# The squares of a layernorm on ScalarE instead of VectorE, in a graph network kernel

### Which function is being tuned?

```python
def _layernorm(x, axis=-1, eps=1e-05):
    m = jnp.mean(x, axis=axis, keepdims=True)
    v = jnp.var(x, axis=axis, keepdims=True)
    return (x - m) / jnp.sqrt(v + eps)

h = relu(_layernorm(x)); x = x + L0(h)   # three times: gather rows, weigh, add up by destination
h = relu(_layernorm(x)); x = x + L1(h)   # two mean-aggregating layers with matmuls
h = relu(_layernorm(x)); x = x + L2(h)   # relu(h[src] + edge_attr), added up
h = relu(_layernorm(x)); x = x + L3(h)   # gather, weigh, add up
```

### What does the change do?

The product of the centred rows with themselves, two VectorE instructions of 128x448, becomes one ScalarE instruction of 128x896 with the function Square. VectorE raises a semaphore for it and waits for another before it sums the squares. The counts of VectorE's waits per block (`per`) go down by one for each layernorm.

```diff
+        xc_ready, sq_ready = sem("xc_ready"), sem("sq_ready")
...
             def root(base, i, per, j):
+                act.wait_ge(xc_ready, i * per + (base + j + 1))
+                nc.scalar.activation(sq[:, :], xc[:, :], ACT.Square).then_inc(sq_ready, 1)
                 act.wait_ge(var_ready, i * per + (base + j + 1))
                 nc.scalar.activation(sd[:, :], var[:, :], ACT.Sqrt, bias=lneps[:, :], scale=1.0 / F).then_inc(sd_ready, 1)
...
                 halves(xc3, xv, bc(mean[:, :], F), ALU.subtract)
-                halves(sq3, xc3, xc3, ALU.mult)
+                dve.sem_inc(xc_ready, 1)
+                dve.wait_ge(sq_ready, i * per + (base + j + 1))
                 V.tensor_reduce(var[:, :], sq3, axis=AX.X, op=ALU.add).then_inc(var_ready, 1)
...
-            per = {0: 44, 1: 7, 2: 7, 3: 29, 4: 17, 5: 23, 6: 29, 7: 12}
+            per = {0: 43, 1: 7, 2: 7, 3: 26, 4: 16, 5: 21, 6: 26, 7: 11}
```

More of the change, by code:

```diff
@@ L206, in gnn_kernel @@
         dn_dma, dn_in, dn_done, dn_out = sem("dn_dma"), sem("dn_in"), sem("dn_done"), sem("dn_out")
-        var_ready, sd_ready = sem("var_ready"), sem("sd_ready")
+        var_ready, sd_ready, xc_ready, sq_ready = sem("var_ready"), sem("sd_ready"), sem("xc_ready"), sem("sq_ready")
         ah_ready, tp_ready, aht_ready, m1_ready, h1t_ready, m2_free = (
```

### What does the profiler show before the change?

How to read it: one execution, slowest core, us unless ns; L and a number is a source line. 1 busy time by engine, 2 the same in 40 slices (tenths; PEclk the granted TensorE clock), 3 DMA queues, 4 the chain that set the end, 5 groups by cost and what they waited for, 6 DMA issues and landing times. The chain is left out here.

```text
span 5752.3 us, 44720 instructions
## 1 busy us (share of the span) xinstructions
PE 2250.0 (39%) x10655; PEld 1866.2 (32%) x10655; DVE 2984.0 (52%) x5918; ACT 782.4 (14%) x1610; POOL 4192.0 (73%) x3563
## 2 busy tenths in 40 slices
PE   5553546453776534766602223333233322220000
PEld 3332545452765534655501222222122212210000
DVE  8776564643333313333207886555466668884331
ACT  4442000000000000000001221122122212220000
POOL 6774677776788885888887776777577767755777
PEclk8776555555555555555555556666555556555555
DMA  5111333343223222332222221111111112212110
GB/s 175 39 39 40 76 63 64 70 80 58 27 28 28 22 9 32 34 28 22 15 20 73 76 76 50 51 51 51 35 47 51 50 43 64 64 54 68 48 48 9
DMA packets 294590, 283.91 MB, mean 49 GB/s; under 512 B 214186, under 2 KB 246352, under 8 KB 294400
## 3 DMA queue, kind: packets, MB, share of 16 engines
q0 software_dynamic: 245280, 63.27, 13.8%
q1 hardware_dynamic: 41040, 174.91, 8.6%
q10 hardware_dynamic: 8192, 44.96, 2.1%
HBM read 155.39 MB, written 135.27 MB: 51 GB/s over the span
## 5 line engine op out<-in xcount | busy, mean ns | idle before, releaser
L478 POOL DMA_INDIRECT adds<-xs,aidxst x1176 | 1842.1, 1566 | 605.4 <-issue 474.5
L450 POOL DMA_INDIRECT g<-sums,idxst x1176 | 1171.5, 996 | 381.7 <-issue 381.7
L782 PE MATMUL m<-xs 128*128 128x32 f32 x2352 | 723.4, 401 | 466.6 <-DVEq L1157 242.1
L782 PEld LDWEIGHTS m<-xs 128*128 128x128 f32 x2352 | 640.6, 332 | 483.4 <-DVEq L1157 253.4
L785 PE MATMUL m<-xs 128*128 128x32 f32 x2352 | 722.5, 401 | 0.0
L785 PEld LDWEIGHTS m<-xs 128*128 128x128 f32 x2352 | 642.5, 333 | 0.0
L695 PE MATMUL tp<-identx,ah 128*128 128x128 f32 x784 | 178.5, 382 | 1152.7 <-DVE ah L1067 1152.6
L695 PEld LDWEIGHTS tp<-identx,ah 128*128 128x128 f32 x784 | 145.7, 208 | 1222.8 <-DVE ah L1067 1160.0
L776 PE MATMUL tp<-identx,srcst 128*128 128x128 f32 x1176 | 315.3, 431 | 572.0 <-DVE srcst L875 392.8
L540 POOL DMA_INDIRECT out_dram<-g,idxst x392 | 396.5, 1011 | 151.1 <-issue 123.7
L701 PE MATMUL m<-hid,wts 128*128 128x512 f32 x448 | 306.3, 776 | 488.4 <-ACT hid L564 488.4
(11 more groups left out here) (200 smaller groups left out, 4313.7 us busy)
## 6 DMA issues: line engine op xcount, KB each, us to landing
adds<-late SPq DMA_DIRECT2D x32, 788.0 KB, 3.7
adds<-dl ACTq DMA_DIRECT2D x28, 896.0 KB, 4.2
g<-adds SPq DMA_DIRECT2D x28, 896.0 KB, 4.6
dl<-adds SPq DMA_DIRECT2D x28, 896.0 KB, 4.6
sums<-late SPq DMA_DIRECT2D x56, 448.0 KB, 2.5
adds<-xs,aidxst POOLq DMA_INDIRECT x1176, 3.0
g<-sums,idxst POOLq DMA_INDIRECT x1176
e<-sums SPq DMA_DIRECT2D x42, 448.0 KB, 3.5
```

The source lines that it names most:

```text
L450: pool.indirect_dma_start(g[s][:, k * width:(k + 1) * width], None, tab, bass.IndirectOffsetOnAxis(idxst[s][:, k:k + 1], 0)).then_inc(g_fu ...
L478: pool.indirect_dma_start(adds[r][:, :], bass.IndirectOffsetOnAxis(aidxst[s][:, k:k + 1], 0), arow[s][:, k * F:(k + 1) * F], None, bounds_ ...
L782: nc.tensor.matmul(m2[:, k * F:(k + 1) * F], sel[:, k * P:(k + 1) * P], amsg[:, k * F:(k + 1) * F], start=True, stop=False)
```

### What were the times without the change?

| what | value |
|---|---|
| median of three runs | 5755.11 us |
| profiled execution: time, span | 5753.97 us, 5752.3 us |
| GpSimd busy | 4192.0 us (73%) |
| VectorE busy | 2984.0 us (52%) |
| TensorE busy | 2250.0 us (39%) |
| ScalarE busy | 782.4 us (14%) |
| chain that ended last | GpSimd 32%, issue 13%, VectorE 2% |

### What did the forecast say?

The prediction took GpSimd's successive gathers to bound the four rounds, and a VectorE, TensorE, ScalarE, VectorE chain the first scatter pass. It summed 2 us (scatter pass, round ends) and 8 us (gathers) to 10 us gained: 5745 us, range 5724 to 5758.

### Faster or slower?

Run time stayed within half a per cent, up by 0.42%.

The changed kernel took 5779.89 us (median of 6, 5776.8 to 5781.99), the kernel before in the same session 5754.9 us: a ratio of 1.0042, 95% interval 1.0032 to 1.0053. It is 24 to 25 us slower; the prediction was 5745 us, in a range from 5724 to 5758.

What follows compares the result with a forecast made beforehand.

Steps and rivals of the forecast that it cites:

- In the four gathering rounds, GpSimd sets the pace; moving VectorE instructions away gives nothing by itself.: Four gathering rounds: gathers follow one another, VectorE waits for their rows; moving 308 VectorE instructions away gains nothing by itself.
- The scatter pass and the round ends, 2 to 3 us gained.: First scatter pass: layernorm on the chain 14 times, 0.1 us gained each; about as much at round ends.
- the 1.1 estimated: ScalarE's Square of 896 elements with bias and two handovers: about 1.1 us, against 1.22 us for two VectorE squares.
- A gather takes 0.94 us, but one that ends as a square begins took 1.17; 8 us come back.: Gathering rounds: squares delay gathers; 0.06 us regained at each of 126 layernorms, 8 us in all.
- this possibility: Gathering rounds: the instruction ahead of the square, which stays, disturbs the gather; then less than 8 us comes back.
- 66 us of delays: All 1176 gathers, mean 996 ns: 0.056 us each lost to meetings with VectorE instructions, 66 us together.
- Its upper bound: Gathering rounds: up to 25 us come back if every square met a gather like the one of 1.17 us.
- The range: Whole kernel: measured time expected from 5724 to 5758 us, around a forecast of 5745 us.
- The rival (Square and Sqrt in different tables, about 5775 us): Each layernorm pays two ScalarE table loads of 1.28 us, about one hidden; about 5775 us; slower by over 0.2%: 0.12.

### Why was the prediction wrong?

- **The main cause.** The change is slower because it shifts VectorE against the gathers, the indirect DMA instructions with which GpSimd fetches rows, one after the other, 0.94 us each when nothing disturbs them. Behind the squares VectorE sums them and then multiplies the centred rows by one over the deviation, in two halves of together 1.16 us (the normalising product). With the change this product starts about 0.16 us earlier after the centring (the rows less their mean, the instructions ahead of the squares), and in that place gathers begin while one of its halves runs and are held about to that half's end: a gather that began 0.72 us into the product lasted 1.28 us. The product's share of held gather time rose from 2.6 to 39.7 us, all gathers of the rounds together from 1556.8 to 1581.6 us, and GpSimd sets the pace of the rounds. Two runs show it: with the squares left on VectorE but in one shorter instruction, the kernel was as slow (1.0054), and with the Square stretched to three ScalarE instructions, 0.19 us longer, gather time went back to 1558.3 us; of the time, a ratio of 1.0029 (1.0019 to 1.0039) was left, mostly by the second cause.
- **A second cause, in the last round.** ScalarE works in program order, and that order puts the Square of the next block behind relus that wait for TensorE: VectorE waited 4.38 us there for the Square in three parts, instead of 1.26. This overlaps with the first cause: with the held gathers gone and the order as in the change, that round stayed at 588.1 us (576.6 before); with the order mended alone it took 585.9 us; with both mended 577.4 us, and the kernel was back at 5754.75 us, a ratio of 1.0006 (0.9996 to 1.0015). How the change's 10 us in this round divide is therefore not a sum of two parts.
- **"In the four gathering rounds, GpSimd sets the pace; moving VectorE instructions away gives nothing by itself."** Right: 183 us of VectorE work went, and no time with it.
- **The scatter pass and the round ends, 2 to 3 us gained.** The wait for the Square is 1.07 us, close to the 1.1 estimated. The pass took 816.2 us instead of 817.3 from its first to its last DMA that adds rows, 1.1 us less where 1.4 were forecast; but two other kernels with the squares on VectorE took 816.7 and 817.8 us there, so a gain of this size is not clear of the scatter. The same gain expected at the ends of the rounds did not show; all four rounds became longer.
- **"A gather takes 0.94 us, but one that ends as a square begins took 1.17; 8 us come back."** This is the step that failed. It priced the squares by one held gather, put a quarter of that delay on each of 126 layernorms, and left every other instruction where it was. The squares had nothing to give back: of the 114 gathers that began while a square ran, none was held. The gather of 1.17 us was held by the centring, in which it began and which the change keeps; the prediction named this possibility, but as a smaller gain. And taking the squares away moved the product behind them: in place of 8 us back, gather time grew by 24.8 us, 0.2 us a layernorm. The prediction's own rows gave the room for this, 66 us of delays, or 0.5 us a layernorm, that hang on which VectorE instruction runs when a gather begins. (Its upper bound is also a little off: 126 meetings of 0.23 us are 29 us, not 25.)
- **The range** carried that error: it reached down 21 us and up 13 from the centre, though delays that hang on places can grow as well as shrink. How far they could have shrunk no run shows: in none of the nine changed kernels did gather time fall below the 1556.8 us of the kernel before.
- **The rival (Square and Sqrt in different tables, about 5775 us)** named the right side for a wrong reason. In the rounds no table was loaded between them; only the first scatter pass has 7 more loads, and it did not become slower. The changed kernel's loads, by line and form:

```profile
L558 ACT ACT_TABLE_LOAD x7 | 9.0, 1283 | 12.6 <-issue 12.6
L560 ACT ACT_TABLE_LOAD x7 | 9.0, 1283 | 0.1
```

### What carries over to other kernels?

Where GpSimd issues indirect DMAs back to back, the duration of a single gather in the timeline, and the VectorE instruction that runs when it begins, say more than VectorE's busy time: work taken off VectorE can cost time by moving the rest. Price such a change by the total of delays that can move, allow for a loss as well as a gain, and look at every instruction behind the one that changes. When a function moves to an engine that works in order, list what stands ahead of it in each round and what that waits for.

### What did the runs show of the hardware?

- A VectorE instruction with two SBUF inputs delays a gather that begins while it runs, about to its end (of an instruction pair, to the end of the half that runs): 0.33 us at 0.72 us into the product, 0.43 at 0.62, and none when the gather is first by 0.03 us or begins where one half ends and the next is due (0.50 to 0.56). In that last place the product took 1.21 us instead of 1.16 (62 cases in the kernel before).
- What follows the product can lengthen the delay. In the first round ten gathers that began 0.72 us into a product with `late<-sq` (one tensor input) right behind it were held 0.64 us, past the product's end. In the third round, with the two-input `xc<-sq,e` behind it, ten gathers in the same place were held 0.32 us. Timelines of the changed kernel in these two rounds:

```profile
3023.05 1.16 DVE L895 TENSOR_TENSOR sq<-xc,rs 128x448 f32<-128x448 f32 x2
3023.76 1.58 POOL L450 DMA_INDIRECT g<-adds,idxst  x1 [0.30 <-issue]
3024.24 0.98 DVE L1234 TENSOR_SCALAR late<-sq 128x448 f32<-128x448 f32 x2
...
4282.69 1.16 DVE L895 TENSOR_TENSOR sq<-xc,rs 128x448 f32<-128x448 f32 x2
4283.42 1.26 POOL L450 DMA_INDIRECT g<-sums,idxst  x1 [0.30 <-issue]
...
4283.99 1.09 DVE L1241 SCALAR_TENSOR_TENSOR xc<-sq,e 128x896 f32<-128x896 f32 x1
```

- Two inputs are not the whole condition. In the changed kernel 13 gathers that began 0.39 us into `sq<-sq,wts`, a TENSOR_SCALAR with one tensor input, were held 0.17 us, to its end; 50 that began in `xc<-m,wts`, whose input `m` lies in PSUM, were not held (0.001 us on average).
- A reduction, with one input, does not delay them: 75 gathers that began inside the `var` reduction in the first and last rounds of the changed kernel lasted 0.002 us longer than undisturbed ones on average. The Trainium skill, "SBUF — State Buffer", section "Who interferes with whom", says this: two SBUF inputs contend with a GpSimd instruction that reads SBUF, whoever issues first has the port for the whole instruction, and a reduction never contends. The trace agrees on the two inputs and on the reduction, and on the order where VectorE is first; where the gather was first (50 products of the kernel before), the product took 1.164 us, no more than elsewhere, and did not wait for the gather's 0.94 us. The section also reports a probe in which such instructions did not stall DMAs issued from GpSimd; these gathers, which take their row numbers from SBUF, were delayed.
- Empty VectorE instructions behind a wait did not serve as a measured delay: two and five both lengthened it by 0.08 us. More ScalarE instructions did: cutting the Square into two and three added 0.10 and 0.19 us.
- Square and Sqrt ran alternately 140 times in the rounds and the last stage without a table load; in the first scatter pass a load stood ahead of 7 of the 14 Sqrts.
